# Softmax weights: VectorE divides the first and the last tile, Pool the two between

**Profile.** The page is one execution under the profiler, slowest core; times in us unless marked ns, Lnnn a source line. Parts: engine busy times, 40 slices in busy tenths (PEclk is TensorE's granted clock), DMA queues, the critical chain, the costliest instruction groups (busy, mean ns, idle before and its releaser), DMA issues.

```text
span 1242.1 us, 38127 instructions
## 1 busy us (share of the span) xinstructions
PE 990.9 (80%) x15437; PEld 876.8 (71%) x15438; DVE 719.5 (58%) x2155; ACT 467.6 (38%) x1041; POOL 169.0 (14%) x238
## 2 busy tenths in 40 slices
PE   3697878788877887788778877887788785499997
PEld 3576767677767776776667666776686674499996
DVE  4556456645763567357735773677366644466663
ACT  3435044514351344234423442344334340255553
POOL 1102010200110011001100110011001010033332
PEclk8798788878987888789888888888887895699999
DMA  9100020002000200020002000200010000011111
GB/s 367 37 14 2 3 78 1 15 3 78 1 14 4 78 1 14 4 77 2 14 4 77 2 14 3 70 9 14 3 57 17 15 3 14 26 39 43 43 39 24
DMA packets 34222, 41.06 MB, mean 33 GB/s; under 512 B 21088, under 2 KB 30720, under 8 KB 32672
## 3 DMA queue, kind: packets, MB, share of 16 engines
q1 hardware_dynamic: 31968, 35.62, 9.7%
q0 software_dynamic: 2112, 3.25, 1.1%
HBM read 26.12 MB, written 6.44 MB: 26 GB/s over the span
## 4 chain that ended last, share of the span: by engine, by line
PE 57%; DVE 19%; issue 8%; ACT 8%; POOL 4%; DMA 1%; SPq 1%; DVEq 0%; POOLq 0%; ACTq 0%
PE ps L422 6%; PE ps L549 5%; PE ps L823 5%; PE ps L795 5%; PE ps L469 5%; PE ps L429 3%; PE ps L689 3%; PE ps L460 3%; PE ps L480 2%; POOL rstd L1046 2%; PE ps L680 2%; POOL arena L1053 2%; ACT arena L874 2%; PE ps L509 2%; PE ps L649 2%
## 5 line engine op out<-in xcount | busy, mean ns | idle before, releaser
L422 PE MATMUL ps<-qkv_w,ln_t 128*128 128x384 f32 (+1 forms) x960 | 154.7, 315 | 17.7 <-ACT ln_t L854 16.6
L422 PEld LDWEIGHTS ps<-qkv_w,ln_t 128*128 128x128 f32 x960 | 143.8, 194 | 26.8 <-ACT ln_t L854 25.5
L1046 POOL TENSOR_TENSOR rstd<-var_eps,cst 128x2 f32<-128x2 f32 x64 | 44.3, 691 | 554.0 <-DVE var_eps L1127 554.0
L1174 DVE TENSOR_REDUCE row_max<-ps 128x12 f32<-128x768 f32 x64 | 59.7, 932 | 92.9 <-PE ps L460 92.2
L469 PE MATMUL ps<-cst,arena 128*128 128x128 f32 x384 | 72.9, 342 | 41.4 <-POOL arena L1053 41.4
L1053 POOL TENSOR_TENSOR arena<-arena,row_inv 128x768 f32<-128x768 f32 x32 | 47.1, 1473 | 332.6 <-DVE row_inv L1185 332.6
L973 ACT ACTIVATE o_t<-ps 128x64 f32<-128x64 f32 (+1 forms) x64 | 14.0, 244 | 204.4 <-PE ps L699 204.4
L874 ACT ACTIVATE arena<-ps 128x768 f32<-128x768 f32 x64 | 49.9, 809 | 108.7 <-PE ps L429 107.3
L469 PEld LDWEIGHTS ps<-cst,arena 128*128 128x128 f32 x384 | 56.0, 175 | 48.3 <-issue 46.9
L549 PE MATMUL ps<-tok_w,x_t 128*128 128x192 f32 x384 | 81.1, 382 | 9.2 <-DMA tok_b<-in_tok_b 9.2
L549 PEld LDWEIGHTS ps<-tok_w,x_t 128*128 128x128 f32 x384 | 78.8, 231 | 9.3 <-DMA tok_b<-in_tok_b 8.9
(11 more groups left out here) (216 smaller groups left out, 1982.8 us busy)
## 6 DMA issues: line engine op xcount, KB each, us to landing
x_t<-in_x SPq DMA_DIRECT2D x8, 1536.0 KB, 7.8
vals<-ln SPq DMA_DIRECT2D x64, 96.0 KB
arena<-resid SPq DMA_DIRECT2D x66, 48.0 KB, 2.0
out_h<-arena POOLq DMA_DIRECT2D x66, 48.0 KB, 1.8
resid<-h SPq DMA_DIRECT2D x32, 96.0 KB, 1.7
arena<-in_w SPq DMA_DIRECT2D x1, 2304.0 KB, 13.9
arena<-in_qkv_w SPq DMA_DIRECT2D x3, 576.0 KB, 9.0
w<-in_w SPq DMA_DIRECT2D x1, 1728.0 KB, 10.6
```

The costliest lines, as they stand in the source:

```text
L422: mm = pe.matmul(dst, ln_t[:, x_c, act_cols], w[:, w_c, w_cols], start=(n == 0), stop=stop and n == len(TERMS) - 1)
L1046: pool.tensor_tensor(rstd[:, p:p + 2], var_eps[:, p:p + 2], half_neg.to_broadcast([128, 2]), ALU.pow).then_inc(s.rstd, 2)
```

**Starting point.**

- time, median of 3 (lowest, highest): 1244.33 us (1244.18, 1244.99)
- the profiled execution's own time; its span: 1243.78 us; 1242.1 us
- busy: TensorE, VectorE, ScalarE, Pool: 990.9, 719.5, 467.6, 169.0 us
- TensorE turning the weights (L469): 72.9 us busy, 41.4 us idle before, ended by Pool's division (L1053), 23 times
- Pool's division (L1053): 47.1 us busy in 32, 1473 ns each
- chain that ended last: PE 57%, DVE 19%, issue 8%, ACT 8%, POOL 4%

**Computes.**

```python
h = _L0_tok_ref(x, L0_tok_W, L0_tok_b)
h = h + _L0_attn_ref(_layernorm(h), L0_attn_w_qkv, L0_attn_w_o)      # causal
h = h + _L0_ffn_ref(_layernorm(h), L0_ffn_W_qkv, ...)                # routed
h = h + _L1_attn_ref(_layernorm(h), L1_attn_qkv_w, ...)
h = h + _L1_ffn_ref(_layernorm(h), L1_ffn_Wg, ...)

# in both of the first two:
attn = jax.nn.softmax(scores, axis=-1)        # per head, over 64 keys
out = jnp.einsum('bhqk,bhkd->bhqd', attn, v)
```

**Patch.** Pool divides tiles 1 and 2 in place of 0 and 1, VectorE tiles 0 and 3 in place of 2 and 3. So that `normed` still counts tiles in order, Pool waits for VectorE's tile 0 before its first division, and VectorE for Pool's tile 2 before its last. VectorE's list from the second shift on was sums 0, shift 2, sums 1, shift 3, sums 2, divide 2, sums 3, divide 3; it becomes sums 0, divide 0, sums 1, shift 2, shift 3, sums 2, sums 3, divide 3.

```diff
--- before.py
+++ after.py
@@ -1047,8 +1047,10 @@
                                        ALU.pow).then_inc(s.rstd, 2)
 
             def divide(s):
-                for t in range(GROUP - 2):
+                for t in (1, 2):
                     weights = prob[:, t, :].rearrange("p (h k) -> p h k", h=HEADS)
+                    if t == 1:
+                        pool.wait_ge(s.normed, done[0])
                     pool.wait_ge(s.inv, done[t])
                     pool.tensor_tensor(weights, weights, row_inv[:, t, :].unsqueeze(2)
                                        .to_broadcast([128, HEADS, SEQ]), ALU.mult).then_inc(s.normed, 1)
@@ -1187,19 +1189,19 @@
                 def divide(t):
                     weights = prob[:, t, :].rearrange("p (h k) -> p h k", h=HEADS)
                     dve.wait_ge(s.inv, done[t])
-                    if t == 2:
-                        dve.wait_ge(s.normed, done[1])
+                    if t == 3:
+                        dve.wait_ge(s.normed, done[2])
                     dve.tensor_tensor(weights, weights, row_inv[:, t, :].unsqueeze(2).to_broadcast([128, HEADS, SEQ]),
                                       ALU.mult).then_inc(s.normed, 1)
 
                 shift(0)
                 shift(1)
                 sums(0)
+                divide(0)
+                sums(1)
                 shift(2)
-                sums(1)
                 shift(3)
                 sums(2)
-                divide(2)
                 sums(3)
                 divide(3)
```

**Effect.** The kernel now needs 0.99% more time.

The changed kernel took 1256.47 us (median of 4 runs, 1253.95 to 1258.15) against 1244.26 us before (4 runs, 1242.35 to 1244.99), a ratio of 1.0099 (95% interval 1.0076 to 1.0122). Run again beside 19 runs of the kernel before it took 1254.93 us (10 runs) against 1245.72 us, a ratio of 1.0061 (1.0039 to 1.0083). Both medians are above the range that was forecast. The profiled execution took 1258.15 us, its span is 1256.5 us.

A forecast was written before the change was run, and what follows sets the result against it. The prediction took the chain of waits up to TensorE's third turning in both attentions to decide: 8 x 0.46 us lost less 8 x 0.17 us gained, +2.3 us, nothing for the clock, giving 1246.7 us, range 1241.5 to 1251.

The forecast's parts named there:

- the path: Chain of waits in both attentions, from scores through VectorE and Pool to TensorE's turnings, then layer norm; +2.3 us forecast.
- Step 1: Third tile's turning in either attention: starts 9.78 us after the first sums (5.92, 0.96, 1.28 and 1.62 us).
- Step 2: Later third turning loses 0.46 us per causal attention, gains 0.17 us per routed one; over eight steps +2.3 us.
- Step 3: TensorE's clock: nothing added; more idling before the second tile's values may cost some tenths of a us.
- Step 4: Whole kernel's time: 1246.7 us forecast, with a range of 1241.5 to 1251 us.
- The rivals: Follow-up explanations: displaced stage starts lose TensorE's clock, or the third tile's late division lengthens the waits; no chances given.

**Why the prediction was wrong: the path was right, the clock was left out.**

**The main cause.** The forecast was 1246.7 us, 2.3 us more than before, and the kernel took 1256.47 and, measured again, 1254.93 us. The change makes TensorE spend more time at 1.2 GHz. Over 13 runs it spent 367 us there, against 343 us in 61 runs of the kernel before. A straight line through those 61 runs, span against time at 1.2 GHz, rises by 0.22 us per us (0.19 to 0.25; 0.23 in the changed kernel's own runs), so 24 us more cost 24 x 0.22 = 5.2 us (3.5 to 7); against the same line the changed kernel is 2.2 us slower at equal clock. Together some 7.5 us: two thirds clock, one third something else. The Trainium skill ("TensorE: Matmul & The Clock Gate", "Terms") puts the penalty at the throttled time times the share of pulses withheld, here a half; an estimate by it is 24 x 0.5 = 12 us. The line measures less than half of it per us, and the line decides; TensorE has 51% of the chain that ended last, so that not all of its lost time need be lost to the kernel is the likely reason, not a tested one.

**What takes the clock away.** In the old order TensorE, once it had the first weights, had work almost without a gap from the second turning on; it waited ahead of the first turning, the first values and sometimes the second turning. The new order starts it 0.6 us earlier and leaves it without work later. In the causal attentions these gaps are 0.59 us ahead of the second tile's values in five of eight steps (1.32 us in the other three) and 0.11 to 0.45 us ahead of the third turning, which Pool's division now releases; in seven of the eight routed ones the larger gap is the one ahead of the third turning, 0.22 to 0.45 us. Filling these gaps with needless turnings brought the time at 1.2 GHz from 364 us to 334 us and the kernel from 1.0061 to 0.9971 of the old one; the same filling in the old kernel, which has no such gaps, left its 343 us as they were and its time at 0.9991. With the change in the routed attention alone the filling took the kernel from 1.0110 to 0.9953 and the time at 1.2 GHz from 386 to 340 us. That the gaps matter is shown by these kernels, and that the earlier first turning does not: the filled kernels keep it (2.34 to 2.36 us behind the first sums, before 2.90). Not all of the time won by filling is the clock's. By the line above it is 6.6 of 11.3 us of the mean span in the changed kernel and 10.1 of 16.3 with the routed attention changed alone; shorter pauses elsewhere can be 4.0 us of the first, but the second has none, and there 6 us stay unexplained.

For the most part the clock does not fall in these gaps. In the causal attentions it is down at the second turning in both kernels (1.5 us instead of 0.85, in seven of eight before and in five of the changed kernel's), ahead of the gaps; in the changed kernel all five were still at 1.2 GHz when the third turning began, before four of the seven. In two more of the changed kernel's causal attentions, with the second turning at the full clock, it fell just behind a gap of 1.32 us. In the routed attentions of these two profiles the time at 1.2 GHz is nearly the same, 55 us before and 58 after.

**Step 1, when the third turning may start: right.** The forecast said 9.78 us behind the first sums in either attention; the changed kernel shows 9.83 and 9.81 us. The work of the divisions was sized rightly too (1.47 us on Pool, 0.96 us on VectorE). The forecast let the third tile's shift move by one division only; in the new order it also stands behind the second tile's sums, which did no harm, as that tile's exponential still ended 0.9 us before its sums began.

**Step 2, what that costs: a sum near the measured rest by luck.** The forecast took 9.32 us (causal) and 9.95 us (routed) from one step of the kernel before as typical and made +2.3 us of the differences. Over the eight steps the kernel before has 9.3 us in three causal attentions, 9.6 in one and 9.84 or more in four, by the clock that TensorE happened to have, and 9.5 us in three routed ones and 9.9 in five. What is left at equal clock, 2.2 us, is close to the 2.3 us, but the halves taken alone go the other way: with the causal attention changed alone, where the forecast had all of the loss (3.7 us), the rest at equal clock is 0.5 us less than before (standard error 0.7), and with the routed one alone, where it had a gain of 1.4 us, it is 3.5 us more (0.3, of four runs). So the rest is not shown to be the path that was forecast.

**Step 3, "I add nothing for the clock": the step that failed.** The forecast saw that TensorE would idle a little more before the second tile's values and put it at some tenths of a microsecond. It was 5.2 us by the line above. The hint was in the timeline: of two equal turnings in one attention the first took 1.41 us and the third 0.87 us, so TensorE's clock was switching inside the attention, where a gap of half a microsecond turned out to have a price of its own. In the causal attention the third turning ran at half clock for its first 1.5 us in six of eight steps, before in three.

**Step 4, the range.** It went from 1241.5 to 1251 us, beside three runs of the kernel before that lay within 0.8 us. The 61 later runs of the same kernel spread from 1238.55 to 1255.52 us, by the time spent at 1.2 GHz (correlation 0.86). The range was narrower than this kernel's own spread.

**The rivals.** That the steps merely start at other moments does not explain the loss, for the two displacements that were tried: the old kernel delayed by 0.5 or 0.9 us in each step took 1.0025 (0.9995 to 1.0056) and 1.0008 (0.9968 to 1.0048) of its time, and the changed kernel with the longer delay stayed at 1.0104. That the third turning comes later does not explain it either: the routed attention, where it comes no later (9.81 us against 9.79 on average), carries the loss when changed alone (1.0110), and the causal one, where it does, costs 1.0035 (0.9996 to 1.0073). These two do not add up to the whole, which the intervals allow.

**What stays open.** More than half of the loss in the first pair of profiles appears in the banded attention, 12 us and more behind the gaps. TensorE's time at 1.2 GHz in its seven stages, and the stages of seven in which the clock fell early (under 42 us behind the routed attention's first maximum; before, 43 us and later), in one profile each (two of the changed kernel):

| kernel | at 1.2 GHz there, us | early falls |
|---|---|---|
| before | 96 | 0 |
| changed | 133, 126 | 4, 2 |
| routed attention changed alone | 140 | 5 |
| causal attention changed alone | 102 | 1 |
| changed, gaps filled | 116 | 4 |
| routed alone, its gaps filled | 106 | 4 |
| before, filled | 109 | 3 |
| before, delayed by 0.5 and by 0.9 us | 116, 109 | 3, 2 |
| changed, delayed by 0.9 us | 106 | 1 |

The time is long where the routed attention has unfilled gaps, with one exception: the changed kernel with the longer delay has 106 us there and is slow all the same (1.0104). The number of early falls does not sort the kernels: the filled ones have four. In both kernels TensorE has pauses in that stage that are longer than most of the new gaps, and in the profile of the changed kernel one of them lies directly ahead of an early fall, that of 514.30 us:

```profile
514.11 0.65 PE L649 MATMUL ps<-arena 32*64 32x64 f32 x34 [1.39 <-issue]
```

Why gaps in the attention lengthen the time at 1.2 GHz in that stage was not isolated; an edit of the banded stage alone was not tried.

**What to carry to other kernels.**

Moving a wait of the matmul engine need not be free even where its sum falls, as that ahead of the turnings did here, from 41.4 to 32.5 us. Look at how long the same matmul takes in different places of the trace: where it takes nearly twice as long in some steps, as the turning did here (1.51 us against 0.85), the clock is switching, and an order that leaves half a microsecond of idleness in the middle of an attention can cost more than it saves at the front. Before a gain of a per cent or less is forecast from one step of a trace, read the same distance in all steps, and compare kernels at equal granted clock as well as by their medians.

**What the runs showed that was not expected.**

- New gaps of 0.59 us (1.32 in three steps) and up to 0.45 us in an attention went with 24 us more at 1.2 GHz in a span of 1253 us (367 against 343 us).
- A needless 0.93 us of VectorE on what looked like the chain, eight times, cost nothing that could be measured (1.0008, 0.9968 to 1.0048).
- Eight more instructions of TensorE in a step moved its pauses without a releaser: 17.5 us ahead of one group of matmuls became 9.0 us, and 11.8 us ahead of another 13.8 us.
- The same kernel took 1242.35 to 1244.99 us in four runs and 1238.55 to 1255.52 us in 61 others.
